# Input loaded row by row, two gate tiles moved among the first convolutions, a turn in quarters and a reordered last unit in a Mamba2 layer

**Profile.** One profiled execution on the slowest core, in us unless ns is written; L12 is line 12 of the kernel. 1 busy time (PEld: TensorE's weight loads), 2 busy tenths in 40 slices (PEclk: granted clock), 3 DMA queues, 4 the chain that ended last, 5 costly groups with the idle time before them and its releaser, 6 DMA issues. The chain is left out here.

```text
span 1805.3 us, 26833 instructions
## 1 busy us (share of the span) xinstructions
PE 1747.2 (97%) x10160; PEld 1390.8 (77%) x10160; DVE 1344.3 (74%) x1624; ACT 1122.1 (62%) x1466; POOL 888.5 (49%) x643
## 2 busy tenths in 40 slices
PE   7889999999999999899999999999999999999998
PEld 6668888887878787778888887878787877786583
DVE  4688888888888988788888888888888888563212
ACT  4776757676766666676757676776667676551120
POOL 3345555554555656355555454555655454453140
PEclk9999999999999999999999999999999999999999
DMA  4733535344534435344635353434435353533130
GB/s 140 245 110 104 173 105 173 106 159 115 156 100 148 128 115 169 106 144 128 208 106 173 100 162 105 157 110 133 146 115 162 110 159 100 162 84 99 30 91 24
DMA packets 166528, 233.00 MB, mean 129 GB/s; under 512 B 26272, under 2 KB 98592, under 8 KB 166144
## 3 DMA queue, kind: packets, MB, share of 16 engines
q1 hardware_dynamic: 166400, 231.28, 42.0%
HBM read 224.94 MB, written 6.29 MB: 128 GB/s over the span
## 5 line engine op out<-in xcount | busy, mean ns | idle before, releaser
L1096 PE MATMUL ring<-hid,w 128*128 128x512 f32 (+1 forms) x3984 | 966.7, 397 | 12.2 <-DVE hid L1024 4.9
L1096 PEld LDWEIGHTS ring<-hid,w 128*128 128x128 f32 (+1 forms) x3984 | 740.6, 189 | 185.7 <-issue 26.8
L509 POOL TENSOR_TENSOR w<-w_room,w 128x512 fp32r<-128x512 f32 (+1 forms) x332 | 424.6, 1287 | 476.0 <-ACT w L616 474.9
L784 DVE SCALAR_TENSOR_TENSOR cacc<-ring,cpar,cacc 128x511 f32<-128x511 f32 (+2 forms) x480 | 358.8, 748 | 223.3 <-ACT cacc L626 210.8
L626 ACT ACTIVATE cacc<-ring,cpar 128x512 f32<-128x512 f32 x160 | 123.8, 774 | 215.9 <-PE ring L1096 209.2
L616 ACT ACTIVATE w<-w_room 128x512 fp32r<-128x512 f32 (+1 forms) x332 | 203.9, 620 | 13.1 <-DMA w_room<-w_pieces 6.4
L694 ACT ACTIVATE E<-E 128x1024 f32<-128x1024 f32 x128 | 135.3, 1057 | 99.8 <-DVE E L867 99.2
L634 ACT ACTIVATE xc<-cacc 128x512 f32<-128x512 f32 x160 | 101.0, 631 | 117.9 <-DVE cacc L784 117.7
L867 DVE TENSOR_TENSOR E<-E,pM 128x1024 f32<-128x1024 f32 x128 | 155.1, 1212 | 1.7
L545 POOL TENSOR_TENSOR yhl<-y,yhl 128x1024 fp32r<-128x1024 f32 x64 | 153.4, 2397 | 0.0
L875 DVE TENSOR_TENSOR E<-E,pM 128x1024 f32<-128x1024 f32 x128 | 149.8, 1211 | 0.0
(11 more groups left out here) (103 smaller groups left out, 2062.5 us busy)
## 6 DMA issues: line engine op xcount, KB each, us to landing
w_room<-w_pieces SPq DMA_DIRECT2D x288, 256.0 KB, 3.0
E<-cs_rows SPq DMA_DIRECT2D x128, 512.0 KB, 4.7
wo_room<-w_out SPq DMA_DIRECT2D x64, 512.0 KB, 5.6
ecsb<-ecs_rows SPq DMA_DIRECT2D x96, 256.0 KB, 4.4
w_room<-ffn_gate SPq DMA_DIRECT2D x20, 256.0 KB, 3.2
w_room<-ffn_up SPq DMA_DIRECT2D x20, 256.0 KB, 3.2
wo_room<-hid_t SPq DMA_DIRECT2D x2, 1024.0 KB, 6.1
acc<-hid_rows SPq DMA_DIRECT2D x8, 256.0 KB, 3.8
```

The costliest lines, as they stand in the source:

```text
L509: pool.tensor_tensor(w[:, k, 1, :, 0:r], w_room[:, k, 1, :, 0:r], w[:, k, 0, :, 0:r].bitcast(F32), ALU.subtract).then_inc(w_lo, 1)
L784: dve.scalar_tensor_tensor(out=o, in0=bank(job)[:, 0:S - d], scalar=cpar[:, u % 2, t, TAPS - 1 - d:TAPS - d], in1=o, op0=ALU.mult, op1=ALU ...
L1096: mm = pe.matmul(bank(job)[0:r, :], w[:, wslot(job), x, k, 0:r], hid[:, v, k, :], start=(i == 0), stop=(i == len(passes) - 1))
```

**Timings so far.**

| what | value |
|---|---|
| median of 3 runs | 1807.91 us |
| the profiled execution's own time, and its span | 1807.14 us, 1805.3 us |
| busy: PE, PEld, DVE, ACT, POOL | 97%, 77%, 74%, 62%, 49% |
| mean granted clock of TensorE | 0.992 |
| matmuls of the projection tiles (L1096) | 3984, 966.7 us busy |
| loads of the input `wo_room<-hid_t` at the start | 2 of 1024 KB |
| ACT copies of the two halves of `hid` begin | 5.7 and 8.9 us |
| dt matmuls (L1175) | begin at 8.96 us, 9.95 us for 64 |
| store of the statistics `stat_rows<-wo_room` | 2048 KB, 8.2 us to landing |
| loads of `E` among the first 90 us | 512 KB each, 7.5 us to landing (median) |

**Task.**

```python
# hidden x: (2, 512, 512); groups G=8, heads 128 of 64 channels, state 128, chunks of 128 tokens
proj = x @ in_proj_w.T
gate, xBC, dt = split(proj)                       # 8192, 8192 + 2*1024, 128
xBC = silu(causal_conv(xBC, conv_w, taps=4) + conv_b)
xs, Bm, Cm = split(xBC)
dt = clip(softplus(dt + dt_bias), 0.001, 100); dA = -head_number * dt
cs = cumsum(dA within a chunk)
Ydiag = (C B^T * exp(cs_l - cs_s) * tril) @ (xs*dt)
Yoff  = exp(cs) * C @ state;  state = state*exp(cs_last) + B^T (exp(cs_last - cs) * xs * dt)
y = (Ydiag + Yoff + D*xs) * silu(gate)
y = y * rsqrt(mean(y^2 over each group) + 1e-5) * norm_w
x = layernorm(x + y @ out_proj_w.T)
x = layernorm(x + (silu(x @ W_gate.T) * (x @ W_up.T)) @ W_down.T)      # 1376 channels
```

**Change tried.** The first loads bring the first batch row alone, in two halves, and the second row after the first weight piece; the dt matmuls wait for the second row at their fifth chunk. Gate tiles 0 and 1 of unit 1 go from step 0 into the list `before`, after the second and the sixth convolution tile of unit 0; all five weight pieces are split ahead of the list; the first exponents are computed after the first eight tiles of that list's second part. At the turn the second row's input comes in four quarters, each loaded, copied, subtracted and waited for by itself. In step 63 feed-forward tile pair 8 goes from after the output projection to before it, and in step 60 the transposes for the next step go ahead of the last tile pair.

```diff
+        row_in = sem("row_in")
+        turn_in = [sem(f"turn_in{k}") for k in range(KT)]
...
         before = [("g", 0, t) for t in range(XT)] + [("c", 0, t) for t in range(CT)]
+        before.insert(XT + 2, ("g", 1, 0))
+        before.insert(XT + 7, ("g", 1, 1))
+        FIRST_E = XT + 8
...
+                if n == 0:
+                    return [[("c", 1, 0)], [], [("c", 1, 1)], [], [("c", 1, 2)]]
...
-                    3: [f[7], [], [], f[8], []]}[q]
+                    3: [f[7], f[8], [], [], []]}[q]
+        TURN = CPB * (G - 1) - 1
... SP
-            sp.dma_start(hid_raw[:, 0:2, :], hid_t[:, 0:2, :]).then_inc(hid_in[0], 16)
             sp.dma_start(w_dt_raw, w_dt).then_inc(w_dt_in, 16)
-            sp.dma_start(hid_raw[:, 2:4, :], hid_t[:, 2:4, :]).then_inc(hid_in[1], 16)
+            for h in range(2):
+                sp.dma_start(hid_raw[:, 2 * h:2 * h + 2, 0:S], hid_t[:, 2 * h:2 * h + 2, 0:S]).then_inc(hid_in[h], 16)
             load_piece(0)
+            sp.dma_start(hid_raw[:, :, S:2 * S], hid_t[:, :, S:2 * S]).then_inc(row_in, 16)
...
-                    for h in range(2):
-                        sp.dma_start(hid_room[:, 1, 2 * h:2 * h + 2, :], hid_t[:, 2 * h:2 * h + 2, S:2 * S]
-                                     ).then_inc(hid_in[h], 16)
+                    for k in range(KT):
+                        sp.dma_start(hid_room[:, 1, k, :], hid_t[:, k, S:2 * S]).then_inc(turn_in[k], 16)
... POOL and ACT (split_lo / split_hi)
-                if job in piece:
+                if job in piece and piece[job] + 3 >= NW:
...
-            for i in range(3):
+            for i in range(NW):
... ACT (DVE alike, with group_sums and exponents in the place of rectified and decays)
-            evacuate(before[XT + 1:])
-            flush()
+            evacuate(before[XT + 1:FIRST_E])
             for h in range(2):
                 rectified(0, h)
             decays(0)
+            evacuate(before[FIRST_E:])
+            flush()
... ACT at the turn (DVE alike, with the subtraction)
-                    for h in range(2):
-                        act.wait_ge(hid_in[h], 32)
-                        act.activation(hid[:, 0, 2 * h:2 * h + 2, :], hid_room[:, 1, 2 * h:2 * h + 2, :], ACT.Copy
-                                       ).then_inc(hid_hi, 1)
+                    for k in range(KT):
+                        act.wait_ge(turn_in[k], 16)
+                        act.activation(hid[:, 0, k, :], hid_room[:, 1, k, :], ACT.Copy).then_inc(hid_hi, 1)
... PE
-                    pe.wait_ge(hid_lo, 2 if a < G else 4)
+                    pe.wait_ge(hid_lo, 2 if a < G else 3 if job == first_of_row else 2 + KT)
...
+                    if job == first_of_row and i % len(PASSES) == 0:
+                        pe.wait_ge(hid_lo, 2 + k + 1)
...
             for c in range(NCH):
+                if c == CPB:
+                    pe.wait_ge(row_in, 16)
...
+                if n == CPB * (U - 1):
+                    x_by_token(n + 1)
                 run(j[4])
-                if n + 1 < NS:
+                if n + 1 < NS and n != CPB * (U - 1):
                     x_by_token(n + 1)
```

More of the change, by code:

```diff
@@ L255, in jobs_of @@
                     2: [f[4], f[5], [], f[6], []],
-                    3: [f[7], [], [], f[8], []]}[q]
+                    3: [f[7], f[8], [], [], []]}[q]
+        TURN = CPB * (G - 1) - 1
         def late(n):
-            return n % CPB == 1 or n == CPB * (G - 1) - 1
+            return n % CPB == 1 or n == TURN
         IN_STEPS = 9
@@ L467, in _ @@
                     load_after(job)
-                if n == CPB * (G - 1) - 1:
+                if n == TURN:
                     sp.wait_ge(conv_mm, cno(G - 1, CT - 1))
-                    for h in range(2):
-                        sp.dma_start(hid_room[:, 1, 2 * h:2 * h + 2, :], hid_t[:, 2 * h:2 * h + 2, S:2 * S]
-                                     ).then_inc(hid_in[h], 16)
+                    for k in range(KT):
+                        sp.dma_start(hid_room[:, 1, k, :], hid_t[:, k, S:2 * S]).then_inc(turn_in[k], 16)
                 if CPB * (G - 1) + 1 < n <= CPB * G + 1:
@@ L1020, in _ @@
                 evacuate(j[4])
[L1021 to L1026, removed]
+                if n == TURN:
+                    for k in range(KT):
+                        dve.wait_ge(hid_hi, 2 + k + 1)
+                        dve.tensor_tensor(hid[:, 1, k, :], hid_room[:, 1, k, :], hid[:, 0, k, :].bitcast(F32),
+                                          ALU.subtract).then_inc(hid_lo, 1)
                 if n > CPB * (U - 1) + 1:
@@ L1082, in ring_free @@
                     pe.wait_ge(f_res, was[1] + 1)
+            first_of_row = jobs_of(TURN + 1)[0][0]
             passes = [(k, a, b) for k in range(KT) for a, b in PASSES]
```

**Outcome.** The edit saved 0.53% of the run time.

The changed kernel takes 1798.76 us (median of 6 runs, 1796.40 to 1800.29) against 1808.05 us before on the same chip: a ratio of 0.9947, 95% interval 0.9934 to 0.9960, 9.3 us less. The profiled execution is the fastest of the six: its own time is 1796.40 us, its span 1794.6 us against 1805.3.

What follows compares the result with a forecast made beforehand. TensorE was taken to bound the kernel (97% busy). Gains of 4.5 + 4.5 + 2.5 + 2.5 = 14 us from 1807.9 gave 1793.9, shaded to 1795 us for waits that reappear, range 1789 to 1802.

Steps and rivals of the forecast that it cites:

- Opening: Kernel start: first batch row loaded alone starts dt matmuls some 3 us earlier, early splits remove 1.6 us; together -4.5 us.
- First convolution tiles: Unit 0's first convolution tiles: moved gate tiles give DVE and ACT room, first exponents go earlier; -4.5 us of 10.2.
- 10.2 us of waits: TensorE's waits around the first convolution tiles: 2.6 us DVE taps, 1.8 late tile, 2.3 E, 3.5 xdt.
- The forecast's own danger: First convolution tiles: early exponents hold DVE until E lands, three-bank ring fills, gain lost, about 1812 us; slower 0.02.
- The first 2.6 us wait: First convolution tiles: TensorE was said to wait 2.6 us for the DVE taps.
- TensorE's wait ahead of the late tile: First convolution tiles: 1.8 us, thought due to a weight piece queued behind the statistics store; arriving sooner makes it longer.
- Turn: Turn to the second batch row: the 4.9 us wait ends after one quarter's load, copy, subtraction; -2.5 us.
- Last unit: 3.8 us wait for red filled, 2 us come back, following matmuls gain 1; with step 60's earlier transposes -2.5 us.

**Why the prediction held, and where two of its terms did not.**

The forecast was 1795 us, range 1789 to 1802; the measured 1798.8 lies inside. It summed four gains from TensorE's waits: 4.5 us in the opening, 4.5 among the first convolution tiles, 2.5 at the turn, 2.5 in the last unit. The traces give +5.2, -2.4, +2.5 and +5.5, 10.7 us in the profiled execution and 9.3 between the medians. Two terms were right in size in that trace; the other two missed by 7 and 3 us in opposite directions, and that the total fell into the range is in part luck.

**Main cause.** About two thirds of the gain are made in the last unit: with its two reorderings alone the kernel took 1801.9 us against 1808.1, 6.2 us less of 9.3. The feed-forward tile pair in front of step 63's square sum fills a time in which TensorE had nothing to do while DVE reduced the squares (3.8 us of wait became 1.9); the transposes of step 60 fill another (1.9 us became 1.2); and the matmuls behind both waits ran faster. The rest is the opening and the turn, less what the stretch behind the opening loses to a late load.

**Opening (said 4.5: 3 from loading the first batch row alone, the rest from splitting the weight pieces early; near in size).** The second half of the first row's input and the dt weights let the dt matmuls begin at 6.59 us instead of 8.96, the fifth chunk never waited for the second row, and the 1.6 us wait for a weight piece's low half went with the early splits: 5.2 us in the changed kernel's trace. Over the six profiled kernels with this opening the second convolution tile began between 44.2 and 46.4 us, against 49.4 and 49.2 in the two without: 2.9 to 5.2 us, 4.0 in the mean. What varies is the landing of the input, whose dt matmuls began between 6.6 and 7.9 us, and how long the 64 dt matmuls took (8.6 to 9.5 us, against 9.6 and 9.7 without). So the 3 us said for the earlier start were too many: 1.6 us in the mean, 2.4 at best.

**First convolution tiles (said 4.5 gained; none came, 2.4 lost in the two traces).** The step that failed is that two gate tiles between the convolutions would give DVE and ScalarE room and remove 4.5 of 10.2 us of waits. The stretch from the second convolution tile to step 1's output projection took 76.8 us in the changed kernel and 74.3 in the kernel before. With the tile order and the first exponents as before, all else changed, the kernel took 1796.2 us, 2.6 less than the changed one, and the stretch 74.4 us. That the 4.5 us did not come is sure; that 2 us were lost is likely but not shown, since the runs of these two kernels overlap (1794.4 to 1798.5 us against 1796.4 to 1800.3), and in the kernel with only the last unit changed, whose code in this stretch is that of the kernel before, it took 76.2 us. Three things were missed.
- The load of `E` for step 1 is issued behind the last weight pieces and 2 MB of output weights. The longer list of first tiles pushed it from 81.3 to 85.3 us while step 0 became shorter, so DVE stood 3.4 us for it at 94 us, with a tile's taps, the state and the scores behind it. With this one load moved up to stand behind three weight pieces, the kernel took 1794.4 us (1793.6 to 1796.3), 4.4 less than the changed one, and the stretch 73.4 us, 3.4 less. So this load alone took all that the stretch lost and more, and with it out of the way the moved tiles and exponents are worth some 1 us against the old order in the traces (73.4 against 74.4 us), not 4.5.
- The forecast's own danger, DVE waiting for `E` of step 0, did not come (0.3 us); but the early exponents cost ScalarE time where it was short. It stood 4.5 us for the late weight piece, then did two rectifications, a table load and two exponentials before the first pass over the next convolution tile, so DVE stood 7.6 us without taps (in the timeline quoted below). Against that, TensorE's 2.3 us wait for `E` ahead of step 0 went. What the early exponents cost or give by themselves was not measured.
- The first 2.6 us wait was never one for DVE's taps. The profile names DVE's `cacc` before and POOL's `w` after, with the same 2.60 us; a wait for several engines is put down to one of them. In the kernel before, DVE was done with that bank at 58.87 us; POOL's subtraction ended at 60.31 and the matmul began at 60.42. It hung on ScalarE, which did the statistics' exponentials ahead of the weight copies in both kernels.

The two timelines that show the second and third point, ScalarE of the changed kernel, and POOL of the kernel before:

```profile
69.44 0.63 ACT L628 ACTIVATE w<-w_room 128x512 fp32r<-128x512 f32 x1 [4.47 <-DMA w_room<-w_pieces]
...
71.50 1.99 ACT L706 ACTIVATE E<-E 128x1024 f32<-128x1024 f32 x2
73.51 1.28 ACT L712 ACT_TABLE_LOAD   x1
74.80 2.01 ACT L712 ACTIVATE E<-E 128x1024 f32<-128x1024 f32 x2
76.72 0.76 ACT L638 ACTIVATE cacc<-ring,cpar 128x512 f32<-128x512 f32 x1
```

```profile
59.05 1.26 POOL L509 TENSOR_TENSOR w<-w_room,w 128x512 fp32r<-128x512 f32 x1 [9.28 <-ACT w L616]
```

ScalarE and DVE do their work in the order written in these traces; the Trainium skill, Perfetto Trace Analysis, section Tensor Engine Instruction (MATMUL, LD_WEIGHTS), says that these engines' queues are strictly first in, first out, and the trace agrees: the first pass over the next tile, which only needed a free ScalarE, stood behind 5.3 us of exponentials and their table load. The table load between is 1.28 us; the Trainium skill, ScalarE: Activation LUTs, section What ACT_TABLE_LOAD costs, has 1283 ns for it, and the trace agrees.

The forecast also said that TensorE's wait ahead of the late tile, whose weight piece lands late, would grow when TensorE comes sooner. It was 1.8 us before and 2.4 after, but not for that reason: with the old tile order the late tile started 26.7 and 27.2 us behind the second convolution tile in the two kernels with the old opening, and 27.1 and 26.6 in the two with the new one, so its weight piece came earlier with everything else. In the three kernels with the gate tiles moved and no further load ahead of its piece it started 27.3 to 27.4 us behind. What the early exponents and the gate tiles each contribute was not separated: in the kernel with the exponents alone put back a silu stood behind them, and TensorE waited 8.6 us for it.

**Turn (said 2.5, because TensorE would wait for a quarter loaded, copied and subtracted instead of the whole; right in size, the loads had no part in it).** The wait is 2.9 instead of 4.9 us, and with the matmuls behind it the place is 2.6 us shorter (753.23 to 760.46 us against 755.87 to 765.71). All six profiled kernels with the quarters wait 2.9 us, both without them 4.9; that is 2.0 us. The rest is the speed of the 12 matmuls behind the wait, which took 3.0 to 5.5 us in the six and 5.1 and 5.5 in the two, so it differs from one execution to the next. No run has the turn alone changed; from the traces, what shortened the wait is copying and subtracting by quarters. The quarter loads themselves had no part that shows: in the kernel before the halves were issued at 748.05 us, and ScalarE's copy began at 757.29, right behind a silu that started at 756.76 and took 0.63 us, not behind a landing.

**Last unit (said 2.5; 5.5 in the trace, 6.2 alone).** The mechanism was right, the size was not. In step 63 the wait did come back as forecast (1.9 of 3.8 us), and the next matmuls gained 1.4 us where 1 was said (3.47 to 2.08). These two are the forecast's own terms, 3.8 less 2 and 1, and already make 2.8 us; so 2.5 us for the whole unit left nothing for step 60. That is the term that was mis-sized: step 60's two waits fell from 0.47 and 1.41 us to 0.38 and 0.77, and the 24 matmuls behind them went from 7.36 to 5.74 us, since the granted clock did not fall (0.89 over the stretch before, 1.00 after, between the two levels of 1.2 and 2.4 GHz). Step 60 gave 2.1 us and step 63 3.4, where both together were put at 2.5. The old order of these two steps was profiled once only, so how often the clock falls in it is open; but the shorter waits make 2.6 us in all, and the medians of 14 and 6 runs differ by 6.2, which points to faster matmuls for most of the rest.

**What to carry to other kernels.**

Before tiles are moved ahead in a list that also sets the order of loads, look up what is issued behind the list's last entry, and which engine would stand waiting for it with other work behind. A wait for several semaphores is put down to one of them in the profile, and here not to the one that ended it; when the named engine was done well before the waiter began, look for the one that ended 0.1 us before it. And a short wait of TensorE just in front of a block of matmuls is worth more than its length when the clock falls in it: compare the duration of the same matmuls elsewhere.

**What was not expected of the hardware.**

- The clock's share is not fixed by the kernel. Step 63's eight matmuls behind the same wait of 1.91 us took 2.08 to 2.10 us in six of the seven profiled kernels that have the reordering and 3.55 us in the seventh (granted clock from 1622 to 1634 us: 1.00 and 0.86). Such a place can move a single trace by 1.5 us with nothing changed in it.
- Step 60's 24 matmuls behind the same last wait of 0.77 us took 5.73 to 5.75 us in five of these seven and 7.31 and 7.32 us in the other two. There the wait before that one differed too: 0.38 us in the five, 1.03 and 0.95 in the two. In one of these two:

```profile
1541.02 0.63 PE L1124 MATMUL ring<-ident,sg 128*128 128x128 f32 x4 [0.95 <-DVE hid L815]
...
1543.06 7.32 PE L1112 MATMUL ring<-hid,w 128*128 128x512 f32 x24 [0.77 <-DVE hid L815]
```

- The first loads: the second half of the first row was copied by ScalarE from 6.53 us in one execution and from 7.87 us in another with the same opening, although the same bytes were issued at the same places in the queue. The 64 dt matmuls behind them took from 8.6 to 9.5 us. The Trainium skill, TensorE: Matmul & The Clock Gate, section Part 1: The HAM clock gate, says that the number of slow matmuls at a kernel's start varies between runs of one kernel; these traces agree.
